# State-space layer of a four-layer block: one merged stage in place of an input stage, a norm stage and a scan stage

**Profile.** How to read it: one execution, slowest core, us unless ns; L and a number is a source line. 1 busy time by engine, 2 the same in 40 slices (tenths; PEclk the granted TensorE clock), 3 DMA queues, 4 the chain that set the end, 5 groups by cost and what they waited for, 6 DMA issues and landing times. The chain is left out here.

```text
span 3237.6 us, 42781 instructions
## 1 busy us (share of the span) xinstructions
PE 2501.1 (77%) x11173; PEld 1749.1 (54%) x11174; DVE 2026.2 (63%) x3184; ACT 1250.0 (39%) x2245; POOL 1584.5 (49%) x1294
## 2 busy tenths in 40 slices
PE   7725655556930878998999994799989989999786
PEld 2311221226720656766777773577767767878443
DVE  3679999997720653465444445566676677565586
ACT  3524344433310433222111121445545545555365
POOL 2356556553077026666566664564555565444111
PEclk9869899997965889999999997799999999999899
DMA  2017465652465359888677765453343444232101
GB/s 88 2 39 262 176 249 194 236 182 106 164 229 204 122 193 320 278 293 297 224 255 248 245 216 172 137 166 111 124 160 120 131 138 146 95 128 94 53 0 52
DMA packets 260695, 538.30 MB, mean 166 GB/s; under 512 B 24400, under 2 KB 90064, under 8 KB 259808
## 3 DMA queue, kind: packets, MB, share of 16 engines
q1 hardware_dynamic: 207296, 347.98, 31.6%
q0 software_dynamic: 44032, 167.80, 15.6%
q10 hardware_dynamic: 9248, 21.11, 1.9%
HBM read 328.14 MB, written 208.67 MB: 166 GB/s over the span
## 5 line engine op out<-in xcount | busy, mean ns | idle before, releaser
L523 PE MATMUL ps_y<-c_state,ident 128*128 128x512 f32 x512 | 270.6, 655 | 202.1 <-DVE c_state L475 202.0
L448 POOL TENSOR_TENSOR b_u<-du,bc 128x1024 f32<-128x1024 f32 x128 | 300.5, 2348 | 211.3 <-DVE c_state L475 177.8
L1713 ACT ACTIVATE prob<-ps_s,neg,q_rs 128x512 f32<-128x512 f32 x256 | 196.9, 773 | 333.2 <-DVE neg L1893 322.9
L1230 PE MATMUL ps_o<-w_dn,hid_t 96*128 x632 | 306.4, 608 | 0.0
L467 DVE TENSOR_TENSOR_SCAN state<-ps_decay,b_u 128x1024 f32<-128x1024 f32 x128 | 293.2, 2290 | 13.7 <-issue 8.7
L1797 POOL TENSOR_SCALAR prob<-prob,rden 128x512 f32<-128x512 f32 x256 | 174.6, 691 | 256.3 <-DVE rden L1901 256.3
L523 PEld LDWEIGHTS ps_y<-c_state,ident 128*128 128x128 f32 x512 | 92.4, 200 | 379.2 <-DVE c_state L475 309.6
L1266 ACT ACTIVATE silu_g<-ps_gu 128x192 f32<-128x192 f32 x159 | 52.5, 330 | 542.8 <-PE ps_gu L1211 542.8
L419 ACT ACTIVATE ps_decay<-delta,a_neg 128x511 f32 x256 | 165.9, 681 | 221.6 <-DVE state L467 221.2
L1211 PE MATMUL ps_gu<-w_gu_high,rows_t_high 128*128 (+1 forms) x636 | 230.1, 362 | 10.8 <-POOL w_gu_low L1095 9.4
L1095 POOL TENSOR_TENSOR w_gu_low<-raw_gu,w_gu_high 128x1536 fp32r<-128x1536 f32 x64 | 222.7, 3480 | 12.0 <-POOL w_gu_high L1093 12.0
(11 more groups left out here) (317 smaller groups left out, 6105.8 us busy)
## 6 DMA issues: line engine op xcount, KB each, us to landing
rows_dram<-zeros SPq DMA_DIRECT2D x15, 3584.0 KB
raw_gu<-in_gate_up POOLq DMA_DIRECT2D x64, 768.0 KB, 5.3
rows<-rows_dram SPq DMA_DIRECT2D x160, 256.0 KB, 3.7
y_dram<-y SPq DMA_DIRECT2D x158, 256.0 KB, 3.2
bc<-bc_dram SPq DMA_DIRECT2D x64, 512.0 KB, 5.7
w_q<-wq_dram SPq DMA_DIRECT2D x64, 512.0 KB, 3.8
w_o<-wo_dram SPq DMA_DIRECT2D x16, 2048.0 KB
w_dn<-in_down POOLq DMA_DIRECT2D x64, 384.0 KB, 5.6
```

The source lines that it names most:

```text
L448: pool.tensor_tensor(out=b_u[:, ec % 2, :, :], in0=m.du[:, ds1(b * EC + ec), :].broadcast_to([P, G, SEQ]), in1=bc[:, par, 0, :, :], op=ALU ...
L523: mm = pe.matmul(ps_y[ec][:, :], c.ident[:, :], c_state[:, ec % 2, g, :], start=False, stop=False)
L1230: mm = pe.matmul(ps_o[par][:, :], hid_t[par][:, k, :], w_dn[:, ds1(slot), k, :].rearrange("p a f -> p (a f)"), start=k == 0, stop=k == 1)
L1713: act.activation(prob[:, qt, :], ps_s[qt % 2][:, :], ACT.Exp, scale=q_rs[:, k % 2, qt:qt + 1], bias=neg[:, qt:qt + 1], accum_out=den[:, qt ...
```

**Old kernel.**

| | us |
|---|---|
| time, median of 3 (lowest to highest) | 3242.12 (3239.49 to 3253.45) |
| the profiled execution: its time, and its span | 3239.04, 3237.6 |
| busy over the span: PE, DVE, POOL, ACT | 2501.1, 2026.2, 1584.5, 1250.0 |
| `du` of the input stage on POOL, first and last start | 60.7, 184.3 |
| `b_u` of the scan stage on POOL, first and last start | 207.5, 709.7 |
| last start of the additions to `X` (L497) | 727.0 |
| DMA engines between 210 and 724 us: mean busy share, rate | 0.59, 207 GB/s |

**Task.**

```
# x: (4, 512, 512) f32; ctx_1024: (4, 512, 256) f32; DI = 512 channels, DS = 16 states, DR = 16, 4 taps
x  = einsum('ed,bld->bel', in_proj_w, ctx_1024)
xc = causal depthwise convolution of x with conv_w (4 taps)
u  = silu(xc + conv_b)
x_dbl = einsum('ke,bel->bkl', x_proj_w, u)          # 48 rows: dt_lo (16), B (16), C (16)
delta = softplus(einsum('er,brl->bel', dt_proj_w, dt_lo) + dt_proj_b)
A = -exp(A_log)
state = state * exp(delta * A) + (delta * u) * B    # scan over the 512 positions, all channels and states
y = sum over states of state * C,  y = (y + D * u) * silu(z),   z = layernorm(X), transposed
X = X + y transposed
```

**Patch.** The three stages become one block, `state_space`. Batch 0's inputs and the norm statistics are made first; those of each later batch are cut into pieces, and each engine's program issues them at fixed steps of the batch before, between its own work for the scan. The scan's loops are written out in full. Within a batch the steps now go through two channel blocks with all 8 pairs of states, then the other two, so two PSUM banks collect `y` and two serve the inputs; `bc` (the rows of B and C, copied to all partitions) is loaded once for every two steps in place of every four, into three buffers in place of two. The softplus is computed as `(pos + mag) + (log - den)` with `den = (1 + mag) - 1`, all sums and `du` on VectorE; the reciprocal and GpSimd's three operations are gone. The copies of `x` and `dbc` out of PSUM go from ScalarE to VectorE, and `pos` goes from VectorE to ScalarE. The zero fills of DRAM are cut into 64 portions in place of 15. The gate, turn and addition at the end of a pair of blocks are placed a few steps into the next pair.

```diff
-def ssm_inputs(nc, c, m, d):
+def state_space(nc, c, m, d):
...
+        PAIR = 2 * NG
+        GROUPS = BATCH * STEPS // 2
+        BR = 3
...
+        bc = p.sb("bc", [P, BR, 2, G, SEQ])
...
+        bank = [p.ps(f"ps_a{i}", [P, SEQ]) for i in range(2)]
+        first_bank = [bank[0], bank[1], ps_y[0], ps_y[1]]
...
+        def block_of(q):
+            b, s = q // STEPS, q % STEPS
+            return b, s, b * EC + s // PAIR * 2 + s % 2
+        def group_of(q):
+            b, s = q // STEPS, q % STEPS
+            return b * (STEPS // 2) + s // 2
...
+            def load_bc(g):
+                b, ng = g // (STEPS // 2), g % NG
+                wait(sp, product_made, 2 * (g - BR + 1))
+                for n in range(2):
+                    src = m.bc_dram[b:b + 1, n * DS + ng * G:n * DS + (ng + 1) * G, :]\
+                        .rearrange("a n l -> a (n l)").broadcast_to([P, G * SEQ])
+                    sp.dma_start(bc[:, g % BR, n, :, :].rearrange("p g l -> p (g l)"), src).then_inc(bc_loaded[g % BR], 16)
...
+                load_bc(g)
...
+                for dram, skip, n in ((m.rows_dram, 0, FILLS * FILL), (m.y_dram, MINT, FILLS * FILL_Y)):
+                    first, last = g * n // GROUPS, (g + 1) * n // GROUPS
+                    if last > first:
...
+            def also(b, s):
+                nb, n = b + 1, b * EC
+                nn = nb * EC
+                more = nb < BATCH
+                if b and s == 0:
+                    pe.wait_ge(pos_made, n + 4)
+                    turn(n - 2, bank[1])
+                if b and s == 2:
+                    pe.wait_ge(x_added, n - 1)
+                    turn(n - 1, bank[1])
+                if s == 16:
+                    pe.wait_ge(*((u_made, nn + 3) if more else (x_added, n)))
+                    turn(n, bank[1])
+                if s == 18:
+                    pe.wait_ge(x_added, n + 1)
+                    turn(n + 1, bank[1])
+                if not more:
+                    return
+                if s == 1:
+                    pe.wait_ge(pos_made, n + 3)
+                    project(nb, 0, bank[0])
+                if s == 3:
+                    pe.wait_ge(x_copied, nn + 1)
+                    project(nb, 1, bank[0])
+                if s == 4:
+                    pe.wait_ge(*((x_added, n) if b else (pos_made, EC)))
+                    project(nb, 2, bank[1])
...
+                if s == 17:
+                    project_u(nb, bank[0])
+                if s == 19:
+                    project_dt(nb, 0, bank[0])
...
+            for q in range(BATCH * STEPS):
+                b, s, n = block_of(q)
+                e, r = s % 2, s % PAIR
+                if r == e:
+                    if n < 2:
+                        pe.wait_ge(pos_made, EC)
+                    else:
+                        pe.wait_ge(y_gated, n - 1)
+                    pe.matmul(ps_y[e][:, :], d_diag[:, n % EC, :], slot(u, n), start=True, stop=False)
+                pe.wait_ge(product_made, q + 1)
+                for g in range(G):
+                    mm = pe.matmul(ps_y[e][:, :], c.ident[:, :], c_state[:, q % 2, g, :], start=False, stop=False)
+                mm.then_inc(product_used, 1)
+                if r >= PAIR - 2:
+                    pe.matmul(ps_y[e][:, 0:2], c.ident[:, :], zero2[:, :], start=False, stop=True).then_inc(y_summed, 1)
+                also(b, s)
...
+            def parts(b, ec, out):
+                n = b * EC + ec
+                act.wait_ge(v_made, n + 1)
+                wait(act, both_made, n - EC + 1)
+                wait(act, den_made, n - EC + 1)
+                wait(act, delta_made, n - EC + 1)
+                act.activation(mag[:, ec, :], out[:, :], ACT.Abs, bias=dt_b[:, ec:ec + 1]).then_inc(mag_made, 1)
+                act.activation(pos[:, ec, :], out[:, :], ACT.Relu, bias=dt_b[:, ec:ec + 1]).then_inc(pos_made, 1)
+            def exponents(b, ecs):
+                for ec in ecs:
+                    act.wait_ge(mag_made, b * EC + ec + 1)
+                    act.activation(mag[:, ec, :], mag[:, ec, :], ACT.Exp, scale=-1.0).then_inc(exp_made, 1)
+            def logarithms(b, ecs):
+                for ec in ecs:
+                    act.wait_ge(exp_made, b * EC + ec + 1)
+                    act.wait_ge(conv_done, b * EC + ec + 1)
+                    act.activation(log_part(ec), mag[:, ec, :], ACT.Ln, bias=1.0).then_inc(log_made, 1)
...
+            def also(b, s):
+                nb = b + 1
+                if s == 3:
+                    gates(b, (0, 1))
+                if s == 6:
+                    gates(b, (2, 3))
+                if nb == BATCH:
+                    return
+                if s == 11:
+                    keep_u(nb, 0, bank[1])
+                    keep_u(nb, 1, bank[0])
+                if s == 16:
+                    keep_u(nb, 2, bank[1])
+                    keep_u(nb, 3, bank[0])
+                if s == 23:
+                    parts(nb, 0, bank[0])
+                if s == 24:
+                    parts(nb, 1, bank[1])
+                if s == 25:
+                    exponents(nb, (0, 1))
+                if s == 26:
+                    logarithms(nb, (0, 1))
+                if s == 27:
+                    parts(nb, 2, bank[0])
+                if s == 28:
+                    parts(nb, 3, bank[1])
+                if s == 29:
+                    exponents(nb, (2, 3))
+                if s == 30:
+                    logarithms(nb, (2, 3))
...
+            act.wait_ge(ready, 1)
+            for ec in range(EC):
+                keep_u(0, ec, first_bank[ec])
+            for ec in range(EC):
+                parts(0, ec, first_bank[ec])
+            exponents(0, range(EC))
+            logarithms(0, range(EC))
+            for q in range(BATCH * STEPS):
+                decays(q)
+                also(q // STEPS, q % STEPS)
...
+            def boths(b, ecs):
+                for ec in ecs:
+                    n = b * EC + ec
+                    dve.wait_ge(exp_made, n + 1)
+                    dve.wait_ge(pos_made, n + 1)
+                    dve.tensor_tensor(out=pos[:, ec, :], in0=pos[:, ec, :], in1=mag[:, ec, :], op=ALU.add)\
+                        .then_inc(both_made, 1)
...
+            def deltas(b, ecs):
+                for ec in ecs:
+                    n = b * EC + ec
+                    dve.wait_ge(both_made, n + 1)
+                    dve.wait_ge(rest_made, n + 1)
+                    dve.tensor_tensor(out=slot(delta, n), in0=pos[:, ec, :], in1=log_part(ec), op=ALU.add)\
+                        .then_inc(delta_made, 1)
...
+            def dens(b, ecs):
+                for ec in ecs:
+                    dve.wait_ge(exp_made, b * EC + ec + 1)
+                    dve.tensor_scalar(out=den[:, ec, :], in0=mag[:, ec, :], scalar1=1.0, scalar2=-1.0,
+                                      op0=ALU.add, op1=ALU.add).then_inc(den_made, 1)
+            def rests(b, ecs):
+                for ec in ecs:
+                    n = b * EC + ec
+                    dve.wait_ge(den_made, n + 1)
+                    dve.wait_ge(log_made, n + 1)
+                    dve.tensor_tensor(out=log_part(ec), in0=log_part(ec), in1=den[:, ec, :], op=ALU.subtract)\
+                        .then_inc(rest_made, 1)
...
+            def also(b, s):
+                n, nb = b * EC, b + 1
+                if b and s == 0:
+                    apply_gate(n - 1)
+                    deltas(b, (2, 3))
+                if b and s == 1:
+                    add(n - 2, bank[1])
+                    dus(b, (2, 3))
+                if b and s == 3:
+                    add(n - 1, bank[1])
+                if s == PAIR - 1:
+                    apply_gate(n)
+                if s == PAIR:
+                    apply_gate(n + 1)
+                if s == 17:
+                    add(n, bank[1])
+                if s == 19:
+                    add(n + 1, bank[1])
+                if s == STEPS - 1:
+                    apply_gate(n + 2)
+                if nb == BATCH:
+                    return
+                if s in (2, 4, 5, 6):
+                    ec = (2, 4, 5, 6).index(s)
+                    keep_x(nb, ec, bank[ec // 2 % 2 if ec < 3 else 0])
+                if s == 18:
+                    keep_dbc(nb, bank[0])
+                if s == 26:
+                    dens(nb, (0, 1))
+                    boths(nb, (0, 1))
+                if s == 27:
+                    rests(nb, (0, 1))
+                if s == 28:
+                    deltas(nb, (0, 1))
+                if s == 29:
+                    dus(nb, (0, 1))
+                if s == 30:
+                    dens(nb, (2, 3))
+                    boths(nb, (2, 3))
+                if s == 31:
+                    rests(nb, (2, 3))
...
+                keep_x(0, ec, first_bank[ec])
+            dve.wait_ge(x_loaded, 16)
+            for t in range(NT):
+                dve.bn_stats(bn6[:, t, :], c.X[:, t, :]).then_inc(n_stats, 1)
...
```

(242 more changed lines are left out.)

285 lines of the change are left out of this document (58 added, 227 removed).

**Predicted.** VectorE was taken to bound the stage: 63 us to the first scan, then 483, 22, 50, 10 idle and 5 tail, near 633; 10 more for late pieces. Gain about 85 us, so 3157 us, range 3128 to 3200.

**Outcome.** The edit saved 2.9% of the run time.

The changed kernel takes 3148.23 us (median; 3144.06 to 3157.21), against 3241.19 us for the kernel before in the same comparison: a ratio of 0.9708, 95% interval 0.9691 to 0.9724, or 93 us less. The profiled execution has a span of 3150.5 us.

A forecast was written before the change was run, and what follows sets the result against it.

The forecast's parts named there:

- Where the pace is set, and what the change hides: Scan stage: VectorE's two main groups fill 483 of some 520 us; inputs of batches 1 to 3 fit TensorE's and ScalarE's idle time.
- Start of the first scan: Batch 0's inputs, still made alone ahead of the scan, put the first scan at about 63 us, an estimate.
- VectorE's work between the steps: Scan loop: a copy, four sums or products and den for 12 channel blocks, about 4.1 us each, 50 in all.
- The 128 steps: Scan loop: VectorE's scans and products take 483 us as before.
- Waits in the loop: Scan loop: 10 us of idle time on VectorE.
- pieces that come late: Scan loop: some input pieces late for a step, above all where ScalarE changes its table twice; 10 us allowed.
- The total: Whole kernel: stage ends near 633 us, not 728; gain about 85 us, 3157 us; chance 0.94 of over 0.5% faster.
- gates and additions: Scan stage: gates and additions to X take 32 x 0.684 = 22 us.
- the tail: End of the scan stage: 5 us.
- DMA: Loads of bc in the scan: twice as often, 34 MB more, which fit the queues; third buffer gives about as much lead.
- The slower kernel of the forecast: Scan: 64 bc loads each 2.8 us late behind the fills, adding 177 us, about 3330 us; chance of slower 0.03.

**Why the prediction was right.**

**Where the pace is set, and what the change hides: right.** The forecast was that VectorE sets the pace of the scan, that TensorE and ScalarE have idle time there, and that the inputs of batches 1 to 3 move into it. This is the main cause of the result: with the same kernel but each batch's inputs made in one piece at its end, the layer ends at 708.3 us in place of 630.2 and the kernel takes 3225.5 us in place of 3148.2, so 78 of the 97.5 us by which the layer ends earlier are lost again when only the spreading is undone. Of the other 19 us the cheaper softplus gives about 10: put alone into the kernel before, it brings the layer's end forward by 9.8 us and the kernel's time by 11 (3230.7 against 3242.1 us). It gives no more because the old softplus was hidden behind TensorE's work on the next batch, 36.4 us a batch with either formula, except at the last batch.

**Start of the first scan: right.** Forecast about 63 us from batch 0's chain, measured 62.7. The forecast listed the operations of this chain without adding them up, so how near it came is in part luck; in it GpSimd's first two operations (first fence) already held VectorE up, with two `den` of 5.05 us (second fence) where the two before them took 0.94.

```profile
52.54 5.11 POOL L513 TENSOR_TENSOR b_u<-du,bc 128x1024 f32<-128x1024 f32 x2 [16.31 <-DVE du L557]
```

```profile
52.88 5.05 DVE L563 TENSOR_SCALAR den<-mag 128x512 f32<-128x512 f32 x2
```

**VectorE's work between the steps: too small by 39 us.** The forecast priced the inputs of 12 channel blocks at 4.1 us each, 50 us. They took 89 us. The step that failed was this price: a sum or `du` was taken as half of the product with C, `c_state`, which is twice as wide, and so as if it met GpSimd as that one does, and `den` at some 0.4 us. Issued right behind the product, most pairs of these operations meet GpSimd's 2.35 us operation `b_u`, which the product's end releases, and the one issued after GpSimd has started stands still until GpSimd has ended (2.84 us against 0.68 for the other): the subtraction took 1712 ns on average in the loop, delta 1688, den 1493, du 1111. Placed ahead of the product, when GpSimd has just ended, they took 706, 690, 506 and 687 ns, the seven groups together 48 us, and the kernel 3108.9 us. With GpSimd's operation cut to half they took between the two, and the kernel 3122.8 us.

**The 128 steps: too large by 26 us.** They were carried over as 483 us, the busy time before; scans and products took 292.2 and 164.7. The product fell from 1484 ns on average to 1287. It too reads only SBUF: in the kernel before, its 1.37 us (median) end 1.1 us after `b_u` ends, and 1205 ns are left of it when GpSimd's operation is half as long. Where another piece stands between two steps, `b_u` ends before the next product begins, and the product takes 1.19 us. That is where nearly all of it was gained: from start to start on VectorE's timeline, waits for TensorE left out, a step took 3.73 us on average before; in the changed kernel the 68 steps that another scan follows directly took 3.71, the other 60 took 3.32. GpSimd also waited less for the rows of B and C, 24.2 us in place of 33.1, but the 3.71 leave little for that.

**Waits in the loop: right in size.** The forecast allowed 10 us of idle time. Before, VectorE waited for TensorE at the end of each batch, 20.7 us in all (11.3 ahead of the gate, 9.4 ahead of the addition), which the forecast did not name. With the gate, the turn and the addition placed behind later steps 3.2 us are left. Against that stand 8.1 us in which VectorE waited for TensorE's pieces (2.9 for the projections, 5.2 for the product that gives dt, B and C). Together that is 11.3 us. A further 10 us, allowed for pieces that come late, above all at ScalarE's table changes, was not needed: no scan waited for ScalarE.

**The total: right, in part by luck.** The forecast for the kernel was 3157 us, measured 3148.2. Its sum came out at 633 us for the layer's end, or 643 with the 10 us for late pieces; measured 630.2. Taken from start to start on VectorE's timeline, the loop of the kernel before is 477 us of steps, 20 of gates and additions and 21 of waits, together 517.8; that of the changed kernel is 452, 20 and 11, and 85 for the inputs, together 567.5. Against the forecast's 483, 22, 10 and 50, and 5 for the tail, which is in the other terms already, the inputs took 35 us more and the steps 31 less. The mechanism was right; that these two errors nearly cancel was not foreseen.

**DMA: right.** Loading B and C twice as often did not hold the scan; GpSimd waited 24.2 us for it, 12 times, 4.0 us at most. The slower kernel of the forecast, at 3330 us, in which each of the 64 loads comes 2.8 us late, did not come.

**Open.** The layer ends 97.5 us earlier, the kernel is 93 us faster. In the profiled executions the experts' stretch from its first to its last product took 778 us before and 790 after, but 772 with the softplus alone, 783 with the inputs in one piece and 785 with the sums ahead of the product. The stages merged go with the longer of these stretches, and TensorE's granted clock was 0.98 or 0.99 in all five, but each is a single execution; whether the change costs the later layers some us stays open.

**What to carry to other kernels.**

When one engine is busy for the whole of a long stage, the serial preparation of the next piece belongs between its steps; count then what that engine itself must do more, here 89 us as built and 48 with the sums ahead of the product, for 147 us saved ahead of the stage. Where on that engine the added pieces stand matters as much as what they are: look in the timeline at what each of its own ends releases on GpSimd, and place operations that read only SBUF where GpSimd has finished; those that read PSUM can stand where it works, since they kept their time there. One exchange of order, with no operation saved, was worth 39 us here, more than two fifths of the whole change.

**What the runs showed of the hardware.**

A VectorE operation with both inputs in SBUF that is issued while GpSimd works on SBUF stands still until GpSimd has ended: a sum of 128x512 takes 0.68 us alone and up to 2.85 us when issued just after GpSimd began an operation of 2.35 us. So does `den`, which has one SBUF input and a constant: 0.43 us each in the kernel before, where GpSimd was idle, and 2.92 us for two of them beside GpSimd. The order decides: a sum issued 0.26 us before GpSimd began kept its 0.68 us, and GpSimd's operation took 2.63 us. Operations with an input in PSUM beside one in SBUF, as the scan (2.28 us), the gating of `y` and the addition to X (0.68 us), keep their time under the same GpSimd operation, and so do copies out of PSUM (0.68 us).

The Trainium skill, SBUF — State Buffer, section "Who interferes with whom", states the rule behind this: an instruction of VectorE with two SBUF inputs contends with a GpSimd instruction that reads SBUF, one in a two-port mode contends too, and whoever comes first keeps the shared ports for its whole instruction. The runs here agree: 1455, 1048 and 700 ns for the same subtraction (all 16 of a kernel) with GpSimd's operation beside it, with half of it, and with it just ended; and the 2.63 us are those of a GpSimd operation that came second.
